# Rounds of a slot look-up closed one iteration later, the fourth scatter issued behind the next gathers, and key square sums moved between engines, in a fused attention and mixture-of-experts layer

## What was changed

Four things change. `finish_round` of all rounds but the first is run by VectorE in the following iteration, after step 1 (before: in the same iteration, after step 6, or 7 for the second round). The scatter of an iteration's fourth expert is issued by GpSimd in the following iteration, behind the four gathers, which themselves now stand ahead of the key and value work of the iteration. The square sums of the keys of blocks 3, 4 and 5 are reduced by VectorE, in one instruction for each half, where GpSimd took four additions; ScalarE writes these squares transposed. The loads of the first routing rows are issued ahead of the loads of the constants, and in iteration 35 GpSimd computes the first roots of the last network between the product and the additions of its first read.

```diff
--- before.py
+++ after.py
@@ -126,7 +126,7 @@
 def roots_at(I, place):
     own = tiles_of(I)
     if I == FILL:
-        return (0, 1) if place == 1 else ()
+        return (0, 1) if place == 2 else ()
     if refill_at(I):
         b = refill_at(I)[0]
         return {0: (b, b + 1), 1: (b + 2,)}.get(place, ())
@@ -146,8 +146,12 @@
 
 def finish_at(I, s):
     if I == R1 + 1:
-        return {5: 0, 7: 1}.get(s)
-    return I - R1 if s == 6 and rounds_at(I) else None
+        return {5: 0}.get(s)
+    return I - 1 - R1 if s == 1 and rounds_at(I - 1) else None
+
+
+def sums_on_vector(k):
+    return X0 <= (k - 1) * NB2 + 3 <= X1
 
 
 ROUNDS_END = R1 + NR - 1
@@ -517,6 +521,13 @@
                         sp.sem_inc(xt_ld[i], AHEAD * NB2 // 2 * 16)
                         front_load(AHEAD * NB2 + i, AHEAD, i, i)
 
+            def route_load(I, k, q, h):
+                for b in range(2):
+                    sp.dma_start(x4[h][BLK * b:BLK * (b + 1), :, :], x_r[k, q, b]).then_inc(x4_ld[h], 16)
+
+            sp.wait_ge(xs_used, 4)
+            sp.wait_ge(xa_ready, AHEAD * NB2)
+            route_load(0, 0, 0, 0)
             sp.dma_start(rw_s[:, :, :], router_wT.rearrange("(c p) n -> p c n", p=P)).then_inc(const_ld, 16)
             sp.dma_start(wsgu_s[:, :, :], ws_gate_up.rearrange("(c p) n -> p c n", p=P)).then_inc(const_ld, 16)
             sp.dma_start(wsd_s[0:FH, :, :], ws_down.rearrange("(c p) n -> p c n", p=FH)).then_inc(const_ld, 16)
@@ -531,10 +542,6 @@
             sp.dma_start(xw_d[TOK:TOK + P, :], zeros).then_inc(zero_st, 16)
             sp.dma_start(acc_d[TOK:TOK + P, :], zeros[:, 0:D]).then_inc(zero_st, 16)
 
-            def route_load(I, k, q, h):
-                for b in range(2):
-                    sp.dma_start(x4[h][BLK * b:BLK * (b + 1), :, :], x_r[k, q, b]).then_inc(x4_ld[h], 16)
-
             def rows_store(I):
 
                 k, q, h = I // NB2, I % NB2, I % 2
@@ -623,9 +630,6 @@
                     back_rows(i)
                 sp.sem_inc(rows_free, 1)
 
-            sp.wait_ge(xs_used, 4)
-            sp.wait_ge(xa_ready, AHEAD * NB2)
-            route_load(0, 0, 0, 0)
             for I in range(NI):
                 h, j, f, i = I % 2, I % NB2, front_of(I), I - R0
                 if 2 <= I < 2 + LATE:
@@ -656,10 +660,10 @@
                         weights_store(i - 2)
                         count_store(i - 2)
                 if I == R1:
+                    count_store(NRT - 2)
+                    count_store(NRT - 1)
                     rows_store(NRT - 1)
                     weights_store(NRT - 2)
-                    count_store(NRT - 2)
-                    count_store(NRT - 1)
                     count_load()
                 for i in tiles_of(I):
                     back_sums(i + 2)
@@ -923,7 +927,11 @@
                     residual(i - 1)
                     route_lowered(i - 1)
                 back_roots(I, 0)
-                if k < NBLK and j in (3, 4):
+                if X0 <= I and I + 1 < X1:
+                    gather(n + 1, (n + 1) % 2)
+                if X0 < I <= X1:
+                    scatter(n * RT - 1, 3, 1 - h)
+                if k < NBLK and j in (3, 4) and not sums_on_vector(k):
                     square_sums(k, j - 3)
                 if k < NBLK and j == 6:
                     value_factors(k)
@@ -932,8 +940,6 @@
                     scale_values(k, 1)
                     scale_gates(k)
                 if X0 <= I < X1:
-                    if I + 1 < X1:
-                        gather(n + 1, (n + 1) % 2)
                     reads(I, h, 0, j, lambda: scatter(n * RT, 0, h))
                     scatter(n * RT + 1, 1, h)
                     if summed(I):
@@ -941,7 +947,6 @@
                         scatter(n * RT + 2, 2, h)
                     else:
                         reads(I, h, 1, j, lambda: scatter(n * RT + 2, 2, h))
-                    scatter(n * RT + 3, 3, h)
                 else:
                     reads(I, h, 0, j, lambda: back_roots(I, 2))
                     if 1 <= i <= NRT:
@@ -1039,6 +1044,12 @@
                 dve.wait_ge(vals_ready, k * 3)
                 v.reciprocal(rk[:, :, :], n2[:, :, :]).then_inc(rk_ready, 1)
 
+            def square_sums(k, s):
+
+                dve.wait_ge(sq_ready, k * 2 + s + 1)
+                dve.wait_ge(rk_ready, k)
+                v.tensor_reduce(n2[:, s, :], sq[:, :].rearrange("p (t d) -> p t d", d=DH), AX.X, ALU.add).then_inc(n2_ready, 1)
+
             def stage_keys(L, G):
 
                 t0 = L % NB2 * ST
@@ -1209,6 +1220,8 @@
                 dve.wait_ge(prod_done, I * 2)
                 for s in range(ST):
                     step(I, h, s, at, m_)
+                    if s == 4 and j in (3, 4) and I // NB2 + 1 < NBLK and sums_on_vector(I // NB2 + 1):
+                        square_sums(I // NB2 + 1, j - 3)
                     if s == 5 and j == 5 and I // NB2 + 1 < NBLK:
                         key_factors(I // NB2 + 1)
                     r = {2: 0, 3: 1, 5: 2, 6: 3}.get(s)
@@ -1334,7 +1347,8 @@
             def stage_squares(k, s):
                 act.wait_ge(*keys_in(k, s))
                 act.wait_ge(n2_ready, k * 2 + s)
-                a_.activation(sq[:, :], win[1][:, k & 1, s].rearrange("p d t -> p (d t)"), ACT.Square).then_inc(sq_ready, 1)
+                to = sq[:, :].rearrange("p (t d) -> p d t", d=DH) if sums_on_vector(k) else sq[:, :].rearrange("p (d t) -> p d t", t=BLK)
+                a_.activation(to, win[1][:, k & 1, s], ACT.Square).then_inc(sq_ready, 1)
 
             def key_norms(k):
                 act.wait_ge(n2_ready, k * 2 + 2)
```

## What the kernel has to compute

```python
xn = _layernorm(x)
out = x + attn(xn) + moe(xn)

def attn(x):                     # 16 heads of 16
    u = layernorm(x, ln1_g, ln1_b)
    q, v = (u @ Wq) * Dh ** -0.5, u @ Wv
    k = u @ Wk;  k = k / (norm(k, per head) + 1e-6)
    beta, g = sigmoid(u @ Wb), sigmoid(u @ Wg)
    for t in range(512):         # per sequence and head
        S = S * g[t]
        S = S + beta[t] * outer(k[t], v[t] - k[t] @ S)
        o[t] = q[t] @ S
    x = x + o @ Wo + bo
    return x + gelu(layernorm(x, ln2_g, ln2_b) @ w1 + b1) @ w2 + b2

def moe(x):                      # 64 experts, 8 per token, 128 slots per expert
    probs = softmax(x @ router_w.T)
    w, ids = top_k(probs, 8);  w = w / sum(w)
    # the first 128 tokens of each expert, in order of token, get its slots
    y = (silu(xb @ w_gate) * (xb @ w_up)) @ w_down      # xb: the gathered tokens of an expert
    return sum over a token's experts of w * y  +  (silu(x @ sg) * (x @ su)) @ ws_down
```

## Where the time went without the edit

| | before |
|---|---|
| median of 3 runs | 1986.22 us (1980.47 to 1987.17) |
| profiled execution, its own time | 1985.27 us |
| its span in the trace | 1983.5 us |
| VectorE (DVE) busy | 1737.6 us, 88% |
| GpSimd (POOL) busy | 1605.7 us, 81% |
| TensorE (PE) busy | 1435.0 us, 72% |
| ScalarE (ACT) busy | 905.4 us, 46% |

### One profiled run, no edit

The page is one execution under the profiler, slowest core; times in us unless marked ns, Lnnn a source line. Parts: engine busy times, 40 slices in busy tenths (PEclk is TensorE's granted clock), DMA queues, the critical chain, the costliest instruction groups (busy, mean ns, idle before and its releaser), DMA issues. The chain is left out here.

```text
span 1983.5 us, 31377 instructions
## 1 busy us (share of the span) xinstructions
PE 1435.0 (72%) x8802; PEld 1247.1 (63%) x8802; DVE 1737.6 (88%) x4961; ACT 905.4 (46%) x2609; POOL 1605.7 (81%) x1367
## 2 busy tenths in 40 slices
PE   6776777887745657474745558888988988778748
PEld 5665666776634546363645447777877777667636
DVE  3689999999998889888987888999999999998980
ACT  4444455555535543444443335555554444334313
POOL 5469999898987878787788788989898899897861
PEclk9877778877877777786867769899899999979868
DMA  8574345533465565846467522242223311111120
GB/s 182 148 156 109 72 94 142 130 74 72 94 138 146 134 145 137 205 101 154 102 158 188 131 49 55 60 127 82 57 56 105 85 53 52 59 51 45 43 48 16
DMA packets 337168, 201.23 MB, mean 101 GB/s; under 512 B 208226, under 2 KB 327716, under 8 KB 336996
## 3 DMA queue, kind: packets, MB, share of 16 engines
q1 hardware_dynamic: 318724, 168.43, 34.5%
q0 software_dynamic: 15616, 30.55, 7.0%
q10 hardware_dynamic: 2656, 0.26, 0.1%
HBM read 127.58 MB, written 71.60 MB: 100 GB/s over the span
## 5 line engine op out<-in xcount | busy, mean ns | idle before, releaser
L823 POOL TENSOR_TENSOR rp<-S,qs 128x2048 f32<-128x2048 f32 x113 | 513.7, 4546 | 105.1 <-DVE S L1127 74.0
L1112 DVE SCALAR_TENSOR_TENSOR vwin<-S,gwin,bank 128x256 f32<-128x256 f32 x1024 | 483.2, 472 | 0.4
L1127 DVE SCALAR_TENSOR_TENSOR S<-S,gwin,bank 128x256 f32<-128x256 f32 x1024 | 482.5, 471 | 0.3
L1117 DVE TENSOR_REDUCE nu<-vwin 128x16 f32<-128x272 f32 x1024 | 437.4, 427 | 0.3
L1121 DVE TENSOR_TENSOR bank<-nu,bank 128x256 f32<-128x256 f32 x1024 | 430.0, 420 | 0.6
L1759 PE MATMUL bank<-region 128*128 128x128 f32 x2048 | 288.6, 301 | 0.0
L1759 PEld LDWEIGHTS bank<-region 128*128 128x128 f32 x2048 | 273.6, 215 | 18.3 <-issue 17.7
L831 POOL TENSOR_TENSOR r<-rp 128x1024 f32<-128x1024 f32 x113 | 274.5, 2429 | 7.1
L1639 PE MATMUL bank<-xaT,wqkvg 128*128 128x128 f32 (+1 forms) x1792 | 239.8, 286 | 11.5 <-ACT xaT L1299 8.4
L1770 PE MATMUL bank<-region 128*128 128x256 f32 x1024 | 236.8, 386 | 0.0
L1639 PEld LDWEIGHTS bank<-xaT,wqkvg 128*128 128x128 f32 (+1 forms) x1792 | 214.7, 189 | 25.3 <-ACT xaT L1299 12.0
(11 more groups left out here) (157 smaller groups left out, 2385.8 us busy)
## 6 DMA issues: line engine op xcount, KB each, us to landing
qkv_d<-stg SPq DMA_DIRECT2D x192, 128.0 KB, 2.3
region<-in_L_ffn_w_gate SPq DMA_DIRECT2D x64, 192.0 KB
region<-in_L_ffn_w_up SPq DMA_DIRECT2D x64, 192.0 KB
region<-in_L_ffn_w_down SPq DMA_DIRECT2D x64, 192.0 KB
region<-in_L_attn_x SPq DMA_DIRECT2D x16, 512.0 KB, 7.7
region<-in_L_attn_x SPq DMA_DIRECT2D x32, 256.0 KB, 4.8
xw_d<-region SPq DMA_DIRECT2D x32, 256.0 KB, 3.5
acc_d<-region SPq DMA_DIRECT2D x32, 256.0 KB, 4.2
```

What stands on the lines that cost most here:

```text
L823: g.tensor_tensor(rp[:, :, :].rearrange("p (a v) d -> p a v d", v=DH), S[h][:, lo:lo + HS].rearrange("p t s (v d) -> p (t s) v d", v=DH), ...
L1112: m[G] = mark(v.scalar_tensor_tensor(products_of(I, s, G)[0], earlier(h, s, G).rearrange("p (v d) -> p v d", v=DH), gwin[:, I // NB2 & 1, ...
L1117: m[G] = mark(v.tensor_reduce(nu[:, G], products_of(I, s, G)[1], AX.X, ALU.add))
L1127: ins = v.scalar_tensor_tensor(S[h][:, s, G], earlier(h, s, G), gwin[:, I // NB2 & 1, G, 1, t:t + 1], outer[G], ALU.mult, ALU.subtract)
```

## A guess before measuring

VectorE was taken to set the sum, since GpSimd gains more: 43.0 - 7.3 - 8 = 27.7 us, and 4 us for shorter product waits, off 1986.2 gives about 1954 us, range 1936 to 1972.

## Timing with the edit

Faster: a run takes 2.8% less time than it did.

The changed kernel takes 1929.45 us (1928.69 to 1931.82) where the one before takes 1985.67 us: a ratio of 0.9723, 95% interval 0.9704 to 0.9743, about 55 us less. The profiled execution took 1931.82 us, with a span of 1930.1 us.

A forecast was written before the change was run, and what follows sets the result against it.

The forecast's parts named there:

- Both engines count: Expert iterations: GpSimd reads VectorE's states, VectorE's products need rows GpSimd gathered, so only a saving on both counts.
- The wait for marks: VectorE at the end of nearly every round: 43.0 us in 13 waits, all taken off one iteration boundary later.
- The fourth scatter: GpSimd: its 3.2 to 3.6 us wait for the third scatter's landing goes behind the gathers, about 16 x 3.2 = 51 us.
- VectorE sets the sum: Expert iterations: GpSimd gains more than VectorE, so VectorE's gain of 27.7 us is what counts.
- The square sums: Six key reductions come onto VectorE at 1.21 us each, 7.3 us; six sums of 3.18 us leave GpSimd, 19 us.
- The late load of w1: w1 and the expert weights queued behind it wait for the last round, closing about 8 us later: 8 us lost once.
- The orders of the loads: Load queue: the first routing rows, issued earlier, were counted as nothing.
- The 4 us booked for shorter waits for products: Earlier gathers shorten some of VectorE's 34.2 us of waits for expert products; 4 us taken.
- the earlier roots of the last network: GpSimd's earlier roots were counted as nothing.
- The prediction's way to the other side: Removed 43 us return as waits for expert products; reductions and late w1 load stay: about 1996 us; chance of slower 0.06.

## Afterwards

### Why the prediction was right in direction and wrong in size

**The main cause.** The gain of 55 us is the sum of three things that the runs separate: about 32 us from the look-up rounds and the fourth scatter moved together, 11 us from the orders of the loads, and 11 to 12 us from the six square sums that left GpSimd. Most of it is idle time of VectorE in the expert iterations 19 to 30, which fell from 46.6 to 6.5 us. Its direct cause was the wait of `finish_round` for ScalarE's marks (what `count_up` writes), but it could go only because GpSimd became faster as well: with the rounds alone moved, the wait for marks vanished, VectorE's wait for expert products rose from 34.2 to 76.2 us, and the kernel gained 4 us.

**The forecast.** It was 1954 us, with 1936 to 1972; measured were 1929 us. Forecast and measurement differ by 25 us, and the steps below account for them.

**Both engines count.** The prediction said that only a saving on VectorE and GpSimd both would count. Within iterations 19 to 30 that was right: the rounds alone moved saved 4.4 us there, the fourth scatter alone 1.4, both together 28.1. For the whole kernel it was wrong: the scatter alone, which saves on GpSimd only, took about 24 us off, 16.0 of them in the last four expert iterations.

**The wait for marks.** Taken off whole, 43 us. In the changed kernel 1.2 us of it is left. Right as to the wait, and so is the reason: one boundary later, the marks are long there. As time it was too much: the rounds and the scatter together took 32 us off the kernel.

**The fourth scatter.** It was to lose its wait of 3.2 us in all 16 iterations, 51 us of GpSimd. Behind gathers 0.30 us is left as a rule, but part of the wait only moved: ahead of the 16 fourth scatters GpSimd's idle time fell by 37.7 us, and ahead of the first scatters of an iteration it rose by 16.4. Where a first scatter waited over 1 us, the result that it adds had been written by ScalarE over 20 us before; by the program what is left to wait for is the landing of the fourth scatter. Over all 64 scatters GpSimd's idle time fell from 73.4 to 53.0 us, by 20 and not by 51.

**"VectorE sets the sum", the step that failed.** The prediction found 27.7 us of savings on VectorE and some 70 on GpSimd, and took the smaller one, as if GpSimd would then have time to spare. It compared the savings and not the times that stay, and took an iteration at 30.1 us from the distance of two scatters. Over iterations 19 to 30, GpSimd before took 32.9 us for an iteration and VectorE 31.6; after, 30.2 and 28.5. GpSimd was the slower one on both sides of the change. This didn't show as a wait in most iterations before, since GpSimd may fall behind by some 40 us until VectorE meets late rows; it fell behind from 22.8 to 42.8 us over the expert iterations. So what left GpSimd was worth time:

- *The square sums* were booked as a cost of 7.3 us on VectorE. That cost is there: the group of the six reductions in the changed kernel reads

```profile
L1051 DVE TENSOR_REDUCE n<-sq 128x64 f32<-128x1024 f32 x6 | 7.2, 1207 | 0.0
```

  7.2 us. But with the sums put back on GpSimd the changed kernel took 1941.83 us, some 12 more. The sign of this term was wrong, and with 18 to 20 us it is the largest part of the miss. Of the 10.5 us between the two profiled executions, 5.9 lie in iterations 19 to 30, by more waits for products, and 4.5 in iteration 37, behind the experts, where two of the six sums had held GpSimd up shortly before. The Trainium skill, GPSIMD Engine Reference, section "Elementwise — side-by-side cycle accounting", puts GpSimd at about half of VectorE's speed in such work, 4497 against 2293 ns for an addition of 2048 float32 per partition. The traces agree: a 2048-wide product took GpSimd 4.5 us and VectorE 2.28 us. For a square sum the distance is larger: its four additions took GpSimd 3.5 us, where VectorE's one reduction takes 1.21 us.

- *The lag at the end of the stage.* With the scatter alone moved, the lag stayed at 17 to 25 us and the last four expert iterations fell from 132.3 to 116.3 us.

**The late load of w1.** It was booked as 8 us of loss, in iteration 33. The delay came: TensorE stood 8.2 us ahead of the first product with the expert weights, whose load had begun only behind the last round (the round's last instruction at 1023.41 us, the loads from 1023.60), and VectorE's product after it waited 9.3 us. But in the kernel before, VectorE had already waited 8.2 us at the same product, behind TensorE's wait of 18.4 us for rows that GpSimd gathered late. The timelines, before and then changed:

```profile
1074.84 0.69 PE L1664 MATMUL bank<-ident,region 128*128 128x128 f32 x2 [18.41 <-DMA region<-xw_d,idx_i]
1080.17 0.42 DVE L1051 TENSOR_TENSOR hg_s<-sgu,bank 96x256 f32<-96x256 f32 x1 [8.22 <-ACT sgu L1383]
...
1031.65 1.56 PE L1688 MATMUL bank<-gT,region 128*96 128x128 f32 x6 [8.22 <-issue]
1035.79 0.42 DVE L1062 TENSOR_TENSOR hg_s<-sgu,bank 96x256 f32<-96x256 f32 x1 [9.29 <-ACT sgu L1397]
```

One wait took the place of the other, and the iteration went from 35.7 to 38.0 us, though no wait for marks fell into it before. With the load of w1 put behind the weights, the iteration took 34.3 us, iterations 34 to 37 together 4.8 us more, for a reason that is not shown, and the kernel 1928.8 us: no gain. The term was worth about nothing in the time of the kernel: in its iteration the delay was paid only as far as it outlasted the wait that stood there before.

**The orders of the loads, taken as nothing.** They are worth 11 us: with them alone changed the kernel took 1971.53 us. The first routing rows are what the first routed products hang on, and in the changed kernel VectorE's wait in iteration 1 fell from 8.8 to 1.8 us; and the stores of the last counts, which the change puts ahead of stores of rows and of which the prediction did not speak, cut VectorE's wait for the prefix sums in iteration 18 from 5.1 to 0.9 us. The expert iterations behind did not take the time back: with the loads alone changed, iterations 19 to 34 took 511.2 us, and 511.7 before. The 4 us booked for shorter waits for products are thus not the term that they were meant to be: of the 11.5 us by which that wait shrank, 7.0 lie in iteration 1.

**The sum.** The prediction had 39 us for the rounds and the scatter (43 and 4, less 8 for w1), a loss of 7.3 for the sums and 0 for the loads. The runs show 32, a gain of 11 to 12, and 11. What the earlier roots of the last network are worth is not shown; the gain of the whole less these three leaves about 1 us for them, less than the uncertainty of the three. The prediction's way to the other side was mis-added: 7.3 us of reductions and 8 for the late load on 1986.2 give 2001.5 us (1997.5 with the 4 us for earlier gathers still taken off), and not 1996. That way, the marks' wait coming back as waits for products, is what happened with the rounds alone moved, at 1981.04 us.

### What to carry to other kernels

When two engines feed each other with buffers between, compare the time that each needs for an iteration after the change, not only what each saves; the distance between them over the stage (here 22.8 to 42.8 us) shows who is the slower one even where neither waits. A wait taken from the faster engine alone can turn into another wait: here 43 us of one became 42 us of another. A wait taken from one place of a chain can come back at the next: here 16 of the 38 us that the fourth scatters lost. And a late load cost nothing here where another wait already stood, so look at what the waiting instruction stood for before.

### What the runs showed of the hardware

An indirect scatter on GpSimd holds up its next arithmetic by less than the two records together say: after a scatter that began at 867.56 us and is shown with 1.62 us, the next product began at 868.66 us, 0.5 us ahead of the scatter's end, and is shown with 5.08 us where it takes 4.5 us elsewhere. From the scatter's shown end to the product's are 4.56 us, so the longer record fits an overlap and not slower arithmetic. The mean of these products rose from 4546 to 4600 ns, probably because more of them stand right behind a scatter.
